# Hybrid block, second attention: the first tile's transposes between its projections, its key norm amid the third chunk

## The diff under test

For the first tile alone, a list `T_FIRST` names for each of the six transposes the projection behind which it stands: chunk 2's behind projection 4, chunk 3's behind 5, chunk 0's behind 6, and those of chunks 1, 4 and 5 behind 7. PE and ACT both follow it. On DVE the key norm is armed after chunk 1 as before, but it is no longer finished there: two of its steps are taken inside the rotation of chunk 2, and the others after the sum of chunk 2. The query norm is finished after the loop, which is where it was finished before. No instruction is added or left out, and GpSimd's and SyncE's lists are the same.

```diff
+T_FIRST = [4, 5, 6, 7, 7, 7]
...
             batch_transposes(0)
             for c in range(CHUNKS):
                 project(0, c)
-            for m in range(len(T_ORDER)):
-                transposed(0, m)
+                for m, behind in enumerate(T_FIRST):
+                    if behind == c:
+                        transposed(0, m)
             scores(0, 0)
             scores(0, 1)
...
             for c in range(CHUNKS):
                 square(0, c)
-            for m in range(len(T_ORDER)):
-                copy_transposed(0, m)
+                for m, behind in enumerate(T_FIRST):
+                    if behind == c:
+                        copy_transposed(0, m)
             exponentials(0, 0)
...
             for c in range(KQ):
                 rotate(0, c, norms.step)
                 sums(0, c)
+                if c != K_CHUNKS - 1:
+                    norms.finish()
                 norms.start(c)
-                norms.finish()
+            norms.finish()
             maximum(0, 0, norms.step)
```

## What the kernel has to compute

```python
q = jnp.einsum('btd,ndh->btnh', x, q_kernel)
kv = jnp.einsum('bsd,ckdh->cbskh', x, kv_kernel)
k, v = (kv[0], kv[1])
q = rms_norm(q, q_norm_scale)
k = rms_norm(k, k_norm_scale)
q = apply_rope(q, positions)
k = apply_rope(k, positions)
...
logits = jnp.einsum('btkgh,bskh->bkgts', qg * ATTN_SCALE, k)
probs = softmax(where(mask, logits, min))
enc = jnp.einsum('bkgts,bskh->btkgh', probs, v).reshape(B, T, N, H)
return jnp.einsum('btnh,nhd->btd', enc, out_kernel)
```

## Where the time went without the edit

| | us |
|---|---|
| median of 3 runs (937.13 to 1130.36) | 940.91 |
| the other undisturbed run | 937.13 |
| the profiled execution's own time | 940.09 |
| its span, first to last instruction | 938.2 |
| its mean granted TensorE clock | 0.936 |
| PE busy | 782.5 (83%) |
| DVE busy | 640.7 (68%) |
| ACT busy | 507.5 (54%) |
| POOL busy | 420.7 (45%) |

### Its profile

How to read it: one execution, slowest core, us unless ns; L and a number is a source line. 1 busy time by engine, 2 the same in 40 slices (tenths; PEclk the granted TensorE clock), 3 DMA queues, 4 the chain that set the end, 5 groups by cost and what they waited for, 6 DMA issues and landing times.

```text
span 938.2 us, 17865 instructions
## 1 busy us (share of the span) xinstructions
PE 782.5 (83%) x4618; PEld 665.6 (71%) x4618; DVE 640.7 (68%) x2206; ACT 507.5 (54%) x1283; POOL 420.7 (45%) x319
## 2 busy tenths in 40 slices
PE   6887696889999456798999988999978799998972
PEld 5464576888888344577888867888867688887861
DVE  3563645676776586879768698887855676676753
ACT  2232234777777523565565655555633476777761
POOL 3106574766676513313123131317445076666571
PEclk9997699999999777999999999999989999999995
DMA  9953845887887510000000000002224487888665
GB/s 352 427 213 114 323 145 184 224 215 199 223 215 203 128 61 1 1 2 1 1 1 1 1 1 1 18 1 85 85 78 162 140 220 185 197 221 217 178 146 169
DMA packets 65990, 125.25 MB, mean 133 GB/s; under 512 B 12759, under 2 KB 36951, under 8 KB 64271
## 3 DMA queue, kind: packets, MB, share of 16 engines
q1 hardware_dynamic: 42463, 96.24, 30.8%
q0 software_dynamic: 23472, 28.36, 14.2%
HBM read 75.25 MB, written 53.87 MB: 138 GB/s over the span
## 4 chain that ended last, share of the span: by engine, by line
PE 41%; DVE 28%; issue 12%; DMA 9%; ACT 6%; POOL 2%; DVEq 1%; SPq 1%; ACTq 0%; POOLq 0%
PE bank L329 8%; PE bank L331 7%; PE bank L330 7%; DMA raw<-in_w_gate_up 4%; PE bank L866 3%; DVE over L1765 3%; DVE halves L1588 3%; PE bank L901 3%; DMA over<-token_rows 2%; PE bank L697 2%; DVE over L1727 2%; DVE over L1721 2%; POOL token_rows L1902 2%; PE bank L601 2%; DVE ss L1735 2%
## 5 line engine op out<-in xcount | busy, mean ns | idle before, releaser
L329 PE MATMUL bank<-halves 88*128 88x256 f32 (+2 forms) x548 | 189.3, 345 | 33.8 <-DVE halves L1588 18.3
L331 PE MATMUL bank<-halves 88*128 88x256 f32 (+2 forms) x548 | 169.8, 310 | 0.0
L330 PE MATMUL bank<-halves 88*128 88x256 f32 (+2 forms) x548 | 169.6, 310 | 0.0
L329 PEld LDWEIGHTS bank<-halves 128*128 128x128 f32 (+1 forms) x548 | 105.8, 193 | 53.4 <-issue 39.5
L1902 POOL DMA_INDIRECT token_rows<-xn,slot_ids x96 | 98.5, 1026 | 87.2 <-issue 60.2
L330 PEld LDWEIGHTS bank<-halves 128*128 128x128 f32 (+1 forms) x548 | 106.7, 195 | 1.0
L331 PEld LDWEIGHTS bank<-halves 128*128 128x128 f32 (+1 forms) x548 | 105.4, 192 | 1.1
L1570 DVE TENSOR_TENSOR over<-over,bank 128x176 f32<-128x176 f32 x128 | 42.6, 333 | 66.0 <-ACT over L1093 65.3
L1989 POOL TENSOR_TENSOR over<-over 128x512 f32<-128x512 f32 x16 | 20.6, 1287 | 138.4 <-DVE over L1727 138.4
L1922 POOL DMA_INDIRECT sums_even<-over,row_ids x32 | 56.7, 1773 | 53.4 <-issue 33.7
L1113 ACT ACTIVATE over<-bank,gates 128x256 f32<-128x256 f32 x128 | 60.7, 474 | 33.0 <-PE bank L331 16.3
(11 more groups left out here) (211 smaller groups left out, 2025.4 us busy)
## 6 DMA issues: line engine op xcount, KB each, us to landing
raw<-in_w_gate_up SPq DMA_DIRECT2D x69, 352.0 KB, 3.9
over<-token_rows SPq DMA_DIRECT2D x64, 320.0 KB, 3.2
token_rows<-over SPq DMA_DIRECT2D x10, 1536.0 KB, 21.2
raw<-in_w_down SPq DMA_DIRECT2D x69, 176.0 KB
over<-in_w_qkv_b SPq DMA_DIRECT2D x1, 4096.0 KB, 14.3
raw<-in_w_shared SPq DMA_DIRECT2D x6, 384.0 KB, 9.6
w_out_b_sb<-in_w_out_b SPq DMA_DIRECT2D x1, 2048.0 KB, 39.0
token_rows<-xn,slot_ids POOLq DMA_INDIRECT x96, 2.5
```

Of the source, the lines that this page charges most:

```text
L329: nc.tensor.matmul(out, hi, rhs_lo, start=start, stop=False)
L330: nc.tensor.matmul(out, lo, rhs_hi, start=False, stop=False)
L331: return nc.tensor.matmul(out, hi, rhs_hi, start=False, stop=stop)
```

## Measured

New time over old: 0.9944, so faster.

| | before | changed |
|---|---|---|
| median (22 runs each) | 941.42 us | 936.13 us |
| ratio, 95% interval | | 0.9944 (0.992 to 0.9969) |
| profiled execution's span | 938.2 us | 933.8 us |
| its mean granted clock | 0.936 | 0.942 |

The change makes the kernel faster by 0.56%, 5.3 us, with an interval of 2.9 to 7.5 us (0.31% and 0.8% of 941.42). That is clear of zero and far inside 2%.

A forecast was written before the change was run, and what follows sets the result against it. No engine is full; the first tile's stretch is limited by order and latency. Gain 4.8 (low clock) to 6.6 us (best), 7.2 with unheld norm steps, taken as 5.5: 940.09 less 5.5 gives 934.6 us, range 931 to 939.5.

The forecast's parts named there:

- The held norm step: First tile, DVE: the key norm's third step is held until GpSimd's add of chunk 2 ends, costing 0.8 us.
- R3 not sooner: First tile: DVE's rotation of chunk 3 starts at 355.05 us, where it started before (355.01).
- P4: First tile's projection 4 starts at 351.87 us, 2.8 us sooner, and ends 3.9 us sooner, at full clock.
- T of chunk 3 in front of P6: First tile, PE: chunk 3's transposes await GpSimd's add, costing projection 6 0.25 us of waiting and 0.4 us of transposes.
- P7's copy to the scores: First tile: three transpose groups instead of six follow the last projection, about 4.0 us until the scores begin.
- The scores: First tile: scores begin at 366.5 us, or 367.1 to 367.2 with projection 5 at low clock, instead of 372.15.
- P5's clock open: First tile's projection 5, behind 2.6 us idle, may run at full or low clock; low makes things 0.7 us later.
- The table load: Ahead of the first tile's first exponential: had 0.75 us to spare; a faster score group leaves 0.3 us.
- Part one: First tile: the key norm moves behind the third rotation, so projection 4 starts 2.8 us and ends 3.9 us sooner.
- The second rival: Later tiles: shifted phase puts GpSimd adds onto DVE steps, 0.6 to 1 us each; 939 to 940 us, chance 0.09.
- the one on GpSimd's late add: First tile: norm, key products and GpSimd's chunk 3 add run late, holding PE; gain 3.5, 936.6 us; chance 0.16.
- The slower one: First tile: transposes between projections break up PE, clock stays low from projection 4 on; 942 us, chance 0.04.

The follow-up runs named there:

- after_third: The changed kernel with nothing altered, traced a third time; one run, 934.46 us.
- transposes_only: The changed kernel with the key norm finished at once after chunk 1 again, transposes still between the projections; 937.07 us, ratio 0.9939 to the kernel before.
- after_again: The changed kernel with nothing altered, run once more; 935.96 us, ratio 0.9954 to the kernel before.
- norm_only_filled: The changed kernel with all six transposes behind projection 7 again and 22 idle transposes between projections 4 and 5; one run, 940.01 us.
- norm_only: The changed kernel with all six transposes of the first tile behind projection 7 again; 940.24 us, ratio 0.9987 to the kernel before.
- two_banks: The changed kernel with the first tile's transposes going to banks 2 and 3 in turn; 935.53 us, ratio 0.9942 to the kernel before.
- filled: The changed kernel with idle transposes into free bank 4 before projections 0 and 5 and among tile 0's transposed probabilities; 931.72 us, ratio 0.9892.
- norm_later: The changed kernel with the first tile's key norm rest behind chunk 3's sum and GpSimd's key products behind its chunk 3 add; 935.51 us, ratio 0.9914.
- both_filled: The changed kernel with the edits of two_banks, norm_later and filled, 14 idle transposes ahead of projection 6 replacing the 20 ahead of projection 5; 929.7 us, ratio 0.9836.
- both: The changed kernel with the edits of two_banks and norm_later together; 933.91 us, ratio 0.9914 to the kernel before.

## Afterwards

### Why the prediction was right

The forecast was 934.6 us, a gain of 5.5; measured 936.13, a gain of 5.3. Three traces of the changed kernel have a mean D2 of 339.66, two of the kernel before 344.86: 5.2 us. That 5.5 and 5.3 lie so close is in part luck. The interval alone is 2.9 to 7.5 us; at tile 1's first rotation, where I had worked out the 5.5, the same traces differ by 5.95 us (31.43 less 25.48 on average), and 0.7 us is given back at chunk 5 of tile 1 (5.79 against 5.09 us).

By its steps (the trace's numbers are counted from the first rotation, where the forecast's are counted from 346.21):

- **The held norm step:** 0.8 us forecast, 0.88 or 0.89 measured in all eight traces that keep this order of the norm, each ending with GpSimd's add.
- **R3 not sooner:** forecast 8.84 us behind R0; 9.37 in the first trace, of which 0.70 is R1's delay by P1's low clock; 8.65 in after_third, and 8.80 before. Right.
- **P4:** early and fast, as forecast (after_third: 358.07 - 352.59 = 5.48; forecast 5.66).
- **T of chunk 3 in front of P6:** wait 0.25 and 0.4 us for the transposes; measured 0.39 and 0.41.
- **P7's copy to the scores:** 4.0 forecast, 3.95 measured, three groups for six. This is the term that carries the result, and transposes_only showed it alone. The next paragraph takes it apart.
- **The scores:** 20.3 us behind R0 with P5 at full clock, 20.9 to 21.0 at low clock. Measured 20.72 (P5 at full clock, R1 late by 0.70), and 20.82 in after_third (P5 at low clock).
- **P5's clock open:** full in one trace, low in two.
- **The table load:** 0.3 us to spare forecast, 0.25 measured.
- **The lead is kept:** 6.25 and 6.23 us, between two traces that were both slow at chunk 5 of tile 1 (5.88 and 5.80 us).

Where D1 changes is seen by cutting it at P7's start and at the scores:

| | first rotation to P7 | P7 to scores | scores to tile 1's rotation |
|---|---|---|---|
| before | 15.18 | 10.76 | 5.33 |
| changed | 15.10 | 5.62 | 4.30 |
| after_again | 15.38 | 5.63 | 5.32 |
| after_third | 15.22 | 5.60 | 4.27 |
| transposes_only | 15.63 | 5.59 | 4.27 |
| norm_only_filled | 13.92 | 10.75 | 6.47 |

Of the 6.25 us next to nothing lies ahead of P7 (0.08, with P4 and half of P5 slow in the one trace and P1 in the other). Three rounds of 1.41 us fewer are 4.23 us. The other 0.9 us of P7 to scores is the clock, since the kernel before ran its last two rounds at 1.86 us, and so is the 1.03 us behind the scores. The forecast had both of these terms, the second as its case of scores at full clock. The scores ran at low clock in all five traces with six transposes behind P7 and in two of the nine with three, so the shorter tail and its clock mostly go together; that the one causes the other is not shown.

Two readings were off without hurting the sum. Part one spoke of 3.9 us at P4 and of 0.6 us at P7's end. The experiments leave nothing of it that can be measured: norm_only is at 0.9987 with 1 in its interval, and the three traces with the norm moved alone are at 344.3 to 346.2 us in D2 against 344.2 and 345.5, and transposes_only (339.61) is as good as the whole change. DVE works through the same rotations and steps in either order, which I had written of R3 but not drawn to its end. And I asked about the clock only at P5, at the scores and right behind them. It also falls at P0 (1.3 us and more) and at tile 1's chunk 5, where 4.29 us between two rotations can be 5.6 to 6.9. The second rival, the lead given back in the tiles, has its mechanism there, though with another cause than the one I named: two_banks gave back 0.8 us at that place. Without idle transposes chunk 5 was slow in seven of seven traces with three transposes behind P7 and in two of five with six; whether the new order brings that about is not shown.

Of the rivals, the one on GpSimd's late add lost about 0.1 us (a wait of 0.39 against 0.25 with its hand-over), not 2. The slower one needed the clock low from P4 to tile 1; single pieces of it occurred, P5 or the scores, never the row. What stays open is which idle time lets the clock fall in a given execution: after 2.6 us of it, P5 was full once and low twice.

### What to carry to other kernels

When a prologue is a row of projections and then a row of transposes through one bank, what it costs is the round of transpose, copy and hand-over per group, so put those groups where PE waits anyway, and count the groups that remain behind the last projection. An early start of one piece is worth only what the next wait on the path leaves of it: here the engine that did the same work in another order left 0.1 us of the 2.9 by which P4 was early (P5 starts at 10.15 for 10.28 us). Measure such a change by a distance between two fixed instructions of the trace, since whole executions differ by three times the effect, and look at the clock of every dense piece behind an idle time before a difference is put down to the order.

### What the runs showed that I had not expected

Idle transposes in TensorE's waiting times gave 1.5 us at the place in tile 1 (4.29 for 5.80 us), in two traces of two, and with two waits shortened as well the kernel came to 929.7 us, ratio 0.9836. In the kernel filled PE did nothing but such transposes in the 2.35 us ahead of P5, and the granted clock from P4 to the end of P7 (353.8 to 364.4 us) was 1.00. In 13 of the 14 traces some piece between P0 and the scores ran near 1.2 GHz, and it was not the same piece each time (in norm_later it was P0, ahead of D1); the exception is both_filled. And the faster order alone (both, D1 23.80) was no better than either half of it in a trace in which the clock fell at P6 and P7; the one in which it did not fall gave 22.22. That the 14 turns ahead of P6 held it there is likely but not shown, since norm_later kept the full clock behind the same 2.20 us of idle time.
